# Attention scores by groups of four heads, edge filters in 32-column tiles

### Which function is being tuned?

```python
gray = einsum('bchw,c->bhw', x, w)            # 16 images, 3 x 256 x 256
edges = conv2d(gray, two 3x3 filters)
h = sqrt(square(edges)).sum(filters) / 2      # (16, 256, 256)
# attention over the 256 rows of an image, 16 heads of 64, window 64
q, k, v = split(rms_norm(layernorm(h)) @ w_qkv.T)
q, k = rope(q), rope(k)
attn = softmax(where(0 <= q_pos - k_pos <= 64, q @ k.T / 8, -1e9))
h = h + (attn @ v) @ w_out.T
h = h + ffn(layernorm(h))                     # 16 routed experts, attention of dim 128
```

### What does the change do?

Attention goes by groups of four heads (two pairs) and not by pairs. The scores of a group fill two banks, one for the first heads of both pairs and one for the second heads; query blocks 0 and 1 of a head are one call with 64 rows and 128 columns of the array, blocks 2 and 3 are separate calls in quarters of 64 x 64. The mask, the maximum, the exponentials and the transposes each work on one bank of that layout. The transposed probabilities get a bank of their own. Attend, the split of its output and the output projection are done once a group. Each edge filter gets a bank of its own, written by four calls of 32 columns, and its absolute value is one instruction of 128 partitions instead of four of 32. These banks are the scores' banks, and bank 0 also takes the transposed input. At the start, the stores and reloads of the gray image of images 0 to 2 are issued by GpSimd's queue and not by SyncE's, and half of the rotary table and of the mask is loaded. The banks of the expert stage are renamed.

```diff
                 if q >= key and q - key <= WINDOW:
-                    mask[r, b, c] = mask[WINDOW + r, b, c] = 0.0
+                    mask[WINDOW * (b % 2) + r, b // 2, c] = 0.0
...
-            for n in range(RAW_SLOTS + 1, CHUNKS):
-                load_chunk(n)
-                if n == RAW_SLOTS + 2:
-                    store_gray(sp, 1)
-                if n == RAW_SLOTS + 4:
-                    load_stack(sp, 1)
             sp.wait_ge(w_hi_ready, CHUNKS)
             sp.wait_ge(w_lo_ready, CHUNKS)
...
             inverse_root(0)
+            store_gray(pool, 1, first_stored)
+            load_stack(pool, 1, first_loaded)
             for g in range(GROUPS):
+                rotate(0, g, 0)
+                rotate(0, g, 1)
...
-                rotate(0, g, 1)
+                    store_gray(pool, 2, first_stored)
+                    load_stack(pool, 2, first_loaded)
             normalise(0, 0)
...
-                    last = nc.scalar.activation(
-                        abs_e[strip * STRIP:(strip + 1) * STRIP, which, :, :],
-                        conv_bank(f, half)[at:at + STRIP, :].rearrange("p (t c) -> p t c", t=TT), ACT.Abs)
-                if side == 1:
-                    last.then_inc(abs_done, 1)
+            def edge_size(f, filters):
+                act.wait_ge(conv_done, f + 1)
+                positive(act, h_done, f)
+                for which in filters:
+                    nc.scalar.activation(abs_e[:, which, :, :], bank[which][:, :].rearrange("p (t c) -> p t c", t=TT),
+                                         ACT.Abs).then_inc(abs_done, 1)
 
...
+            def exponent(n, p):
+                act.wait_ge(max_done, PAIRS * n + p + 1)
+                positive(act, t_done, PAIRS * n + p - 1)
+                for b in range(BLOCKS):
                     last = nc.scalar.activation(prob[:, p % 2, b, :], masked[:, p % 2, b, :], ACT.Exp,
                                                 bias=neg_max[:, p % 2, b:b + 1],
                                                 accum_out=total[:, p % 2, b:b + 1])
-                if blocks[-1] == BLOCKS - 1:
-                    last.then_inc(exp_done, 1)
+                last.then_inc(exp_done, 1)
 
             def transposed(n, p):
                 act.wait_ge(t_done, PAIRS * n + p + 1)
-                positive(act, o_done, PAIRS * n + p - 1)
-                nc.scalar.activation(prob_t[:, p % 2, :, :],
-                                     scores_bank_of(n, p)[:, :].rearrange("p (b c) -> p b c", b=BLOCKS),
+                positive(act, o_done, GROUPS * n + p // 2)
+                nc.scalar.activation(prob_t[:, p % 2, :, :], prob_bank[:, :].rearrange("p (b c) -> p b c", b=BLOCKS),
                                      ACT.Copy).then_inc(pt_evac, 1)
 
-            def split_o(n, p):
-                act.wait_ge(o_done, PAIRS * n + p + 1)
-                nc.scalar.activation(o_hi[:, p % 2, :], o_bank[:, (p % 2) * ROWS:(p % 2 + 1) * ROWS],
+            def split_o(n, g):
+                act.wait_ge(o_done, GROUPS * n + g + 1)
+                nc.scalar.activation(o_hi[:, :, :], o_bank[:, :].rearrange("p (a c) -> p a c", a=2),
                                      ACT.Copy).then_inc(o_hi_done, 1)
 
             act.dma_start(x_in[:, :, :, :], x[0].rearrange("c (t p) w -> p c t w", p=P)).then_inc(x_loaded, 16)
             gray_red(0)
-            load_image(1)
...
             def body(n, edges, load):
-                for p in range(PAIRS):
-                    if load and p == 0:
+                for g in range(GROUPS):
+                    if load and g == 0:
                         load_image(n + 3)
-                    if p == PAIRS - 1:
-                        exponent(n, p + 1, range(0, 2))
-                        transposed(n, p)
-                        if edges:
-                            split_x(n + 2)
-                        exponent(n, p + 1, range(2, BLOCKS))
-                    else:
-                        transposed(n, p)
-                        exponent(n, p + 1, range(BLOCKS))
-                    if edges and p == 0:
-                        edge_size(n + 2, 0, 0)
-                    if edges and p == 2:
-                        edge_size(n + 2, 1, 1)
-                    if p == 1:
-                        values(n + 1, 0)
-                    split_o(n, p)
-                    if edges and p == 0:
-                        edge_size(n + 2, 0, 1)
-                    if edges and p == 1:
-                        edge_size(n + 2, 1, 0)
-                    if p % 2 and p > 1:
-                        values(n + 1, p // 2)
-                    if load and p == 2:
+                    if g:
+                        split_o(n, g - 1)
+                        values(n + 1, g - 1)
+                    elif not (isinstance(n, int) and n == 0):
+                        split_o(n - 1, GROUPS - 1)
+                        values(n, GROUPS - 1)
+                    exponent(n, 2 * g + 2)
+                    transposed(n, 2 * g)
+                    exponent(n, 2 * g + 3)
+                    if edges and g == GROUPS - 1:
+                        split_x(n + 2)
+                    transposed(n, 2 * g + 1)
...
             def mask_scores(n, p):
-                done = PAIRS * n + p
-                dve.wait_ge(s_done, done + 1)
-                positive(dve, exp_done, done - 1)
-                nc.vector.tensor_tensor(masked[:, p % 2, :, :],
-                                        scores_bank_of(n, p)[:, :].rearrange("p (b c) -> p b c", b=BLOCKS),
-                                        mask_t[:, :, :], ALU.add).then_inc(masked_done, 1)
+                g = p // 2
+                dve.wait_ge(s_done, GROUPS * n + g + 1)
+                positive(dve, exp_done, PAIRS * n + p - 1)
+                nc.vector.tensor_tensor(masked[:, p % 2, :, :].rearrange("p (a t) k -> p a (t k)", a=2),
+                                        scores_banks(n, g)[p % 2][:, :].rearrange("p (a c) -> p a c", a=2),
+                                        mask_t[:, :, :].rearrange("p t k -> p (t k)").unsqueeze(1)
+                                        .to_broadcast([P, 2, TT * KEYS]), ALU.add).then_inc(masked_done, 1)
...
             def body(n, edges, load):
-                for p in range(PAIRS):
-                    if p:
-                        split_o(n, p - 1)
-                        mask_scores(n, p + 1)
-                        row_max(n, p + 1)
-                    if p == 1 and not (isinstance(n, int) and n == 0):
+                for g in range(GROUPS):
+                    if g:
+                        split_o(n, g - 1)
+                    elif not (isinstance(n, int) and n == 0):
+                        split_o(n - 1, GROUPS - 1)
+                    for p in (2 * g + 2, 2 * g + 3):
+                        mask_scores(n, p)
+                        row_max(n, p)
+                    if g == 1 and not (isinstance(n, int) and n == 0):
                         residual(n - 1)
-                    rotate(n + 1, p // 2, p % 2)
-                    if edges and p == PAIRS - 1:
+                    rotate(n + 1, g, 0)
+                    inverse_total(n, 2 * g + 2)
+                    rotate(n + 1, g, 1)
...
+            def convolve(f):
+                pe.wait_ge(*loaded_stack(f))
+                if isinstance(f, int) and f == 0:
+                    pe.wait_ge(band_ready, 1)
+                elif isinstance(f, int) and f == 1:
+                    pe.wait_ge(x_lo_done, 1)
+                else:
+                    pe.wait_ge(masked_done, PAIRS * (f - 2) + 4)
+                for which in range(2):
+                    for strip in range(STRIPS):
+                        last = nc.tensor.matmul(bank[which][STRIP * strip:STRIP * (strip + 1), :], band[:, which, :],
+                                                stack[:, :, strip, :], start=True, stop=True)
                 last.then_inc(conv_done, 1)
 
...
+            def scores_ready(n, g):
+                pe.wait_ge(moved[g % GROUPS], 16 * MOVES * (n + g // GROUPS + 1))
+                last_image = isinstance(n, int) and n == IMAGES - 1
+                positive(pe, masked_done, PAIRS * n + 2 * (g - 1 if last_image else g))
+            def scores(n, g):
+                banks = scores_banks(n, g)
+                for pair in range(2):
+                    at, to = 2 * (g % GROUPS) + pair, TT * pair * KEYS
                     for head in range(2):
                         rows = slice(HEAD_DIM * head, HEAD_DIM * (head + 1))
-                        if b % 2 or b == 0:
-                            first = key_of(b, 0)
-                            keys = qk[rows, pair, 1, first:first + KEYS]
-                        else:
-                            own = qk[rows, pair, 1, WINDOW * b:WINDOW * (b + 1)]
-                            keys = bass.AP(tensor=own.tensor, offset=own.offset,
-                                           ap=[list(own.ap[0]), [-WINDOW, 2], [1, WINDOW]])
```

(191 more changed lines are left out.)

290 lines of the change are left out of this document (144 added, 146 removed).

### Where does the old version spend its time?

The page is one execution under the profiler, slowest core; times in us unless marked ns, Lnnn a source line. Parts: engine busy times, 40 slices in busy tenths (PEclk is TensorE's granted clock), DMA queues, the critical chain, the costliest instruction groups (busy, mean ns, idle before and its releaser), DMA issues.

```text
span 1568.5 us, 33983 instructions
## 1 busy us (share of the span) xinstructions
PE 1499.7 (96%) x11652; PEld 1365.1 (87%) x11652; DVE 1174.0 (75%) x2767; ACT 532.0 (34%) x1710; POOL 400.3 (26%) x362
## 2 busy tenths in 40 slices
PE   2699999999999999999799999999999999999996
PEld 1588888888888888898699999999999999999994
DVE  4567777777777777776888887888878888778875
ACT  3266666665666666655610011100111000110000
POOL 0344444445444444444300000000000000000001
PEclk8899999999999999999899999999999999999998
DMA  6634444444343444323510000000000000000000
GB/s 203 146 92 102 99 103 113 106 110 113 85 107 95 102 100 111 89 63 78 156 48 1 8 7 7 7 2 5 7 7 7 7 0 7 7 7 7 0 8 14
DMA packets 90172, 91.52 MB, mean 58 GB/s; under 512 B 12939, under 2 KB 85263, under 8 KB 90127
## 3 DMA queue, kind: packets, MB, share of 16 engines
q1 hardware_dynamic: 76303, 74.15, 19.4%
q10 hardware_dynamic: 12544, 12.58, 2.7%
q0 software_dynamic: 1280, 4.20, 0.8%
HBM read 40.51 MB, written 8.43 MB: 31 GB/s over the span
## 4 chain that ended last, share of the span: by engine, by line
PE 80%; DVE 6%; ACT 4%; issue 4%; DMA 3%; POOL 2%; SPq 2%; DVEq 0%; POOLq 0%; ACTq 0%
PE bank L1527 34%; PE bank L1143 12%; PE bank L1572 11%; PE bank L1186 5%; PE bank L1228 4%; PE bank L1213 3%; PE bank L1197 3%; ACT prob L798 3%; PE bank L1126 2%; POOL prob L712 1%; DVE masked L963 1%; SPq L613 1%; PE bank L1560 1%; PE bank L1545 1%; DMA stack<-padded 1%
## 5 line engine op out<-in xcount | busy, mean ns | idle before, releaser
L1527 PE MATMUL bank<-me,mx_hi 128*128 128x384 f32 x2048 | 532.5, 341 | 1.3 <-DVE part L1405 1.1
L1527 PEld LDWEIGHTS bank<-me,mx_hi 128*128 128x128 f32 x2048 | 369.7, 188 | 22.9 <-DVE part L1405 1.9
L1410 DVE SCALAR_TENSOR_TENSOR part<-bank,share,part 128x384 f32<-128x384 f32 x448 | 276.1, 617 | 110.8 <-PE bank L1527 97.4
L1527 PE MATMUL bank<-me,mx_lo 128*128 128x384 f32 x1024 | 344.8, 337 | 0.0
L707 POOL TENSOR_TENSOR rotated<-own_part,other_part 128x512 f32<-128x512 f32 x128 | 163.7, 1279 | 356.5 <-DVE other_part L956 356.3
L798 ACT ACTIVATE prob<-masked,neg_max 128x128 f32<-128x128 f32 x512 | 198.4, 390 | 41.4 <-DVE neg_max L969 40.3
L1453 DVE SCALAR_TENSOR_TENSOR out_part<-bank,share_n,out_part 128x256 f32<-128x256 f32 x448 | 193.8, 478 | 16.4 <-PE bank L1572 12.1
L1527 PEld LDWEIGHTS bank<-me,mx_lo 128*128 128x128 f32 x1024 | 192.4, 188 | 0.0
L1330 POOL TENSOR_TENSOR work<-out_part 128x512 f32<-128x512 f32 x16 | 20.5, 1283 | 592.3 <-DVE out_part L1453 592.3
L1143 PE MATMUL bank<-x_hi,w_hi 128*128 128x256 f32 x512 | 158.9, 310 | 4.8 <-DVE x_lo L946 2.8
L712 POOL TENSOR_TENSOR prob<-prob,inv_total 128x512 f32<-128x512 f32 x128 | 148.0, 1156 | 29.7 <-DVE inv_total L975 25.6
(11 more groups left out here) (143 smaller groups left out, 2842.0 us busy)
## 6 DMA issues: line engine op xcount, KB each, us to landing
qk<-rotated SPq DMA_DIRECT2D x512, 64.0 KB, 2.1
stack<-padded SPq DMA_DIRECT2D x48, 288.0 KB
x_in<-in_x ACTq DMA_DIRECT2D x16, 768.0 KB, 5.5
v_cross<-v SPq DMA_DIRECT2D x128, 64.0 KB, 2.0
padded<-gray SPq DMA_DIRECT2D x16, 258.0 KB, 2.7
out<-work POOLq DMA_DIRECT2D x16, 256.0 KB, 2.6
work<-in_w_moe SPq DMA_DIRECT2D x9, 384.0 KB, 4.0
qk<-in_w_qkv SPq DMA_DIRECT2D x8, 384.0 KB, 4.9
```

The costliest lines, as they stand in the source:

```text
L1410: nc.vector.scalar_tensor_tensor(out=(qkv if e == EXPERTS - 1 else part)[:, t, :], in0=src, scalar=by, in1=part[:, t, :], op0=ALU.mult, op ...
L1527: last = nc.tensor.matmul(dst, s[:, ct, t * P:(t + 1) * P], w[:, e, ct, :], start=(n == 0), stop=(n == 3 * CT - 1))
```

### How fast was the old version?

| | before |
|---|---|
| median time | 1571.95 us |
| the profiled execution's own time | 1570.2 us |
| its span | 1568.5 us |
| TensorE matmul busy in the span | 1499.7 us (96%) |
| VectorE / ScalarE / GpSimd busy | 1174.0 / 532.0 / 400.3 us |
| attention stage, 400 to 500 us: TensorE matmul busy | 99.64 of 100 us |
| the same stretch: VectorE / ScalarE / GpSimd busy | 72.28 / 63.19 / 48.78 us |
| start, 40 to 80 us: TensorE matmul busy | 27.82 of 40 us |
| last attention image, 740 to 780 us: TensorE matmul busy | 30.27 of 40 us |

### What happened to the run time?

Change in run time: +5.2%.

The changed kernel takes 1654.51 us (median of four runs, 1651.1 to 1655.38) where the kernel before takes 1572.31 us (median of four runs): ratio 1.0518, 95% interval 1.05 to 1.0536. It is 82 us slower. The span of the profiled execution grew from 1568.5 to 1652.8 us.

The account below looks back on a forecast made before the run. TensorE was taken to bound the attention stage; 1571.95 us plus 46 us over 14 bodies less 6 us at the start gave 1612 us, put at 1602 as stalls may partly overlap, 80% range 1550 to 1632 us.

Parts of the forecast that it names:

- the side: Whole kernel: slower with chance 0.65, same 0.07, faster 0.28.
- The scores get cheaper: Attention stage on TensorE: score calls in halves and quarters save 4.1 us an image, 4.9 us with fewer changes of kind.
- fewer changes between kinds of calls: TensorE in the attention stage: longer runs of like calls save perhaps 0.8 us an image.
- The waits for ScalarE: Attention: TensorE waits for copies behind four exponentials, for filters' absolute values and the next input's split, 8.2 us an image.
- The net of saving and waiting: Attention stage: 4.9 us saved against 8.2 us of waits, +3.3 us an image, +46 us over 14 bodies.
- The discount: Whole kernel: stalls may partly overlap, so the likeliest time was put at 1602 us and not the sum of 1612.
- The start: Before steady work: the gray image's store gets its own queue, no longer behind SyncE's moves; 6 us taken off.
- The last image and the experts: Expert stage and last image: left level, no change in time.

### Why the prediction had the side right and the size wrong

The main cause of the slowdown is the order of work on ScalarE. After each transpose of probabilities ScalarE did four exponentials (1.56 us) before the 0.57 us copy that TensorE needed next, and it did the high part of the next input and the filters' absolute values behind exponentials as well. TensorE, which bounds the attention stage, waited seven times an image. With the copies moved ahead of the exponentials and nothing else changed the kernel took 1581.4 us in place of 1654.5; with everything that TensorE waits for moved ahead it took 1516.9 us, less than the 1572 us of the kernel before.

- *The scores get cheaper.* The forecast took 4.1 us an image from the scores and 0.8 us from fewer changes between kinds of calls. A group's scores hold TensorE for 412.44 - 411.20 = 1.24 us where two steps took 2 x 1.03, so 0.8 us a group, 3.3 us an image; a 64x128 call costs 0.16 us and a quarter call 0.075 us. All work on TensorE in one image shrank from 44.0 us to 38.7 us (the period at full clock, 48.07 us, less 9.4 us of waits), by 5.4 us. The other 2.1 us are spread over the rest of its calls; how much of them is fewer changes of kind no run took apart. The total was close. The Trainium skill, "TensorEngine Tiling (Array Packing)", Key Properties, says that different tiles can load weights and multiply in parallel; the trace agrees, as quarter calls went from 0.128 us, with two quarters used in turn, to 0.075 us with four.
- *The waits for ScalarE.* The forecast read the order of ScalarE's program and gave 8.2 us of waiting an image. By starts of calls it is 1.05 us twice and 0.65 us once before the second transpose of a group, 1.1 us twice before the product with the values, 2.3 us for the low part of the next input and 2.2 us for the filters' absolute values: 9.4 us in all, at the places forecast. The net of saving and waiting was forecast as +3.3 us an image and measured as +4.0 at full clock. That mechanism was right, and its net size 0.7 us an image too small.
- *The discount.* The sum of the terms was 1612 us, and 10 us were taken off because waits might overlap. They did not: the seven waits lie one behind another in TensorE's timeline and add up in full.
- *The clock, the missing term.* Of the steps that failed this is the largest: the sum held nothing for TensorE's clock, and the range ended at 1632 us. In seven of twelve steady periods (the time from one image to the next) the granted clock fell to half after the two long waits, for the next input and for the filters. That made these periods 51.03 us in place of 48.07, 21 us in all. The other five had the same waits and no fall, and why is open. When the places where TensorE waits for these two were moved behind the product with the values, which needs neither, the waits shrank to 1.4 us at most, no steady period saw a fall, and the time was 1611.1 us. The Trainium skill, "TensorE: Matmul & The Clock Gate", Part 1, says of the clock gate that it has only two states, half and full; the trace agrees, since stretches that lie within a fall show 0.50 and those outside 1.00.
- *The start.* The forecast took 6 us off, as the reload of image 2 no longer queues behind SyncE's moves. The trace shows 5.3 us more up to the transposes of image 2. That figure is loose: two traces of the kernel with everything moved ahead reach this place at 117.96 and at 113.32 us. But the gain did not come. ScalarE now stands at the filters of image 1 before it converts the last four chunks of weights; its row in the timeline is

```profile
51.09 1.09 ACT L781 ACTIVATE abs_e<-bank 128x512 f32<-128x512 f32 x2 [10.43 <-PE bank L1126]
```

  and SyncE's moves, which need all chunks converted, begin at 60.63 us and not at 51.13. The loop's first call comes at 75.10 us (before: 75.71), and the first body then has the same kinds of waits as all others, 8.6 us together. This reading of the start was argued from the trace and not tried by a run.
- *The last image and the experts* were left level and took 5.8 us more. Most of it goes with the same order of work: the stretch from the transposes of image 15 to the first expert product, which holds one more body of the loop, is 87.1 us before and 92.0 us after, but 84.6 us with the copies moved ahead and 80.4 us with everything moved ahead.

By spans: 10 us of discount, 13 x 4.03 - 46 = 6 us of underrated net wait, 21 us of clock, 11 us at the start and 6 us at the end make 54 us. The span grew by 84.3 us where 30 us were forecast, 54 us more; by the medians it is 1654.5 - 1602 = 52.5 us. No term alone makes up the miss; the clock is the largest.

### What carries over to other kernels?

When work is regrouped, list for each engine in its program order what wakes it and what others wait for, and put the results that the bounding engine needs next ahead of work that is needed a group later. Two copies moved ahead were worth 73 us here, about as much as the cheaper calls gave in the steady images (13 x 5.4 = 70 us). If a forecast finds waits of about 2 us in front of TensorE, give the half clock after them a term of its own, between nothing and a fall after every such wait. Take no discount from waits that lie one behind another on the engine that bounds the stage.

### What did the runs show of the hardware that was not expected?

- The falls of TensorE's clock went with how long it waited at once, and not with how long in sum. With 15 of 100 us idle in waits of at most 1.4 us the granted clock stayed 1.00; with one wait of 1.7 us an image it also did. With one wait of 1.9 to 2.0 us it fell in nine of twelve periods, with waits of 2.6 and 2.0 us also in nine, and with waits of 2.2 and 2.0 us in seven. Periods of one kernel with and without a fall had equal waits, so the length of a wait does not settle it alone.
- Less work on TensorE made the kernel slower: eight quarter calls in place of four merged ones saved 0.15 us a group, came with a wait for the next input of 1.9 to 2.0 us in place of 1.66 us and with falls of the clock, and cost 7 us in all (1523.9 against 1516.7 us, medians of four executions each, side by side; they range from 1520.0 to 1526.3 and from 1513.7 to 1518.2 us, but an earlier set of the latter kernel reached 1522.3 us, so the size of the loss is less sure than the longer periods).
- Eight filter calls of 32 columns hold TensorE for 433.11 - 431.25 = 1.9 us at full clock, where the kernel before took twice 1.01 us for two calls of 64 columns each. A narrow call so costs 0.23 us and a wide one 0.5 us, which fits four narrow ones at work side by side.
